# Up products and the second layer's projections in f32r high and low parts, q's inverse norm in the exponential's scale

**Trace summary.** One profiled execution on the slowest core, in us unless ns is written; L12 is line 12 of the kernel. 1 busy time (PEld: TensorE's weight loads), 2 busy tenths in 40 slices (PEclk: granted clock), 3 DMA queues, 4 the chain that ended last, 5 costly groups with the idle time before them and its releaser, 6 DMA issues.

```text
span 210.0 us, 6262 instructions; the slowest of 8 cores (208.9 to 210.0 us)
## 1 busy us (share of the span) xinstructions
PE 201.3 (96%) x2118; PEld 141.8 (68%) x2118; DVE 148.5 (71%) x407; ACT 163.1 (78%) x532; POOL 139.3 (66%) x180
## 2 busy tenths in 40 slices
PE   8999999999989999999999999999999999999991
PEld 2577753464566688877455888864757888788890
DVE  5757679999695878344498976337889456366775
ACT  2475659679999999999987897998799994971310
POOL 2559568999999898941259999114899954511222
PEclk9999999999999999999999999999999999999997
DMA  3799201330022210000004210002221000000001
GB/s 100 171 279 290 67 2 25 82 71 0 5 52 53 50 28 3 5 0 3 0 2 100 58 25 5 0 0 50 53 56 27 3 3 3 0 5 25 12 17 50
DMA packets 7716, 9.33 MB, mean 44 GB/s; under 512 B 841, under 2 KB 5380, under 8 KB 7684
## 3 DMA queue, kind: packets, MB, share of 16 engines
q1 hardware_dynamic: 7528, 8.86, 16.4%
q10 hardware_dynamic: 156, 0.07, 0.1%
HBM read 4.73 MB, written 0.52 MB: 25 GB/s over the span
## 4 chain that ended last, share of the span: by engine, by line
PE 68%; ACT 14%; DVE 8%; issue 5%; POOL 3%; DVEq 0%; ACTq 0%; POOLq 0%
PE shared L561 17%; PE shared L668 7%; ACT probs L1057 6%; PE shared L861 6%; PE shared L875 5%; PE shared L846 5%; PE shared L730 5%; PE shared L839 5%; PE shared L566 3%; PE shared L683 3%; PE shared L700 2%; PE shared L827 2%; PE shared L697 1%; ACT qT L887 1%; ACT probsT L887 1%
## 5 line engine op out<-in xcount | busy, mean ns | idle before, releaser
L561 PE MATMUL shared<-wqkv_s,hM 128*128 128x512 f32 x96 | 46.0, 607 | 0.2 <-DVE hM L1114 0.2
L1057 ACT ACTIVATE probs<-shared,nmx 128x128 f32<-128x128 f32 x128 | 45.5, 397 | 0.6 <-DVE nmx L1280 0.4
L1375 POOL TENSOR_TENSOR rot<-rot,rs 128x512 f32<-128x512 f32 x32 | 40.4, 1276 | 8.2 <-DVE rs L1215 8.1
L1381 POOL TENSOR_TENSOR probs<-probs,rl 128x512 f32<-128x512 f32 x32 | 33.1, 1039 | 17.1 <-DVE rl L1287 17.1
L1400 POOL TENSOR_TENSOR rot<-rot,rnorm 128x512 f32<-128x512 f32 x32 | 33.0, 1045 | 5.2 <-ACT rnorm L981 5.0
L1057 ACT ACTIVATION_READ_ACCUMULATOR probs<-shared,nmx 128x1 f32 x128 | 30.4, 238 | 0.0
L561 PEld LDWEIGHTS shared<-wqkv_s,hM 128*128 128x128 f32 x96 | 16.1, 189 | 16.8 <-issue 6.8
L1214 DVE TENSOR_TENSOR rot<-shared,tab_c 128x512 f32<-128x512 f32 x32 | 21.9, 686 | 6.0 <-ACT sq L973 3.9
L1280 DVE TENSOR_REDUCE nmx<-shared 128x4 f32<-128x512 f32 x32 | 21.0, 683 | 4.0 <-PE shared L839 3.9
L668 PE MATMUL shared<-hnT,w_s 128*128 128x256 f32 x96 | 23.9, 385 | 0.0
L1215 DVE TENSOR_TENSOR rs<-shared,tab_s 128x512 f32<-128x512 f32 x32 | 21.8, 680 | 0.0
(11 more groups left out here) (144 smaller groups left out, 403.3 us busy)
## 6 DMA issues: line engine op xcount, KB each, us to landing
v_even<-v_odd SPq DMA_DIRECT2D x28, 128.0 KB, 2.3
wqkv_s<-in_L_ffn_wqkv_dram SPq DMA_DIRECT2D x2, 768.0 KB, 8.3
w_s<-in_L_ffn_w_dram SPq DMA_DIRECT2D x2, 341.0 KB
xin<-in_L_attn_x_dram SPq DMA_DIRECT2D x2, 256.0 KB, 3.3
ropes<-const_dram SPq DMA_DIRECT2D x1, 512.0 KB, 7.1
wo_s<-in_L_ffn_wo_dram SPq DMA_DIRECT2D x2, 256.0 KB, 7.3
out_dram<-xnew SPq DMA_DIRECT2D x8, 64.0 KB, 1.6
cst<-const_dram SPq DMA_DIRECT2D x1, 256.0 KB, 3.9
```

The costliest lines, as they stand in the source:

```text
L561: return mm(to, hM[z][:, m * P:(m + 1) * P], wqkv_s[:, layer, a * INNER:(a + 1) * INNER], start=True, stop=True)
L1057: last = activation(probs[:, (n - 1) % RING, h, :], bank("scores", z, layer, arg)[:, h * P:(h + 1) * P], ACT.Exp, bias=nmx[:, (n - 1) % RI ...
L1375: g.tensor_tensor(rot[:, slot, a, :], rot[:, slot, a, :], rs[:, slot, a, :], ALU.add).then_inc(s_rope_add, 1)
L1381: g.tensor_tensor(pair, pair, rl[:, (n - 1) % RING, :].unsqueeze(2).to_broadcast([P, 4, P]), ALU.mult).then_inc(s_p_norm, 1)
```

**Timings so far.**

| | before |
|---|---|
| time, two runs | 211.91 and 233.55 us (median 222.73) |
| profiled execution: its time | 211.91 us |
| profiled execution: span of the slowest core | 210.0 us (8 cores: 208.9 to 210.0) |
| granted TensorE clock, mean of a core | 0.993 to 1.000 |
| TensorE busy | 201.3 us, 96% (2118 matmul records) |
| ScalarE busy | 163.1 us, 78% |
| VectorE busy | 148.5 us, 71% |
| GpSimd busy | 139.3 us, 66% |
| chain that ended last, by engine | PE 68%, ACT 14%, DVE 8%, issue 5%, POOL 3% |
| projections (L561), up products (L668) | 46.0 and 23.9 us of TensorE |

**Computes.**

```python
def _layer(x, wqkv, qs, ksc, wo, lg, lb, w1, b1, w2, b2):
    h = shift_token(x)                      # features 64..127 come from the token before
    q, k, v = split(h @ wqkv)               # 8 heads of 64 each: 512 columns apiece
    q, k = rotary_xpos(l2norm(q) * qs, l2norm(k) * ksc)
    sim = einsum('bhwid,bhwjd->bhwij', q * 8, look_around(k))   # windows of 64, own and previous
    o = softmax(masked(sim)) @ look_around(v)
    x = x + o @ wo
    h = layernorm(shift_token(x)) * lg + lb
    a, g = split(h @ w1 + b1)               # 2 x 341 columns ("up")
    return x + (a * gelu(g)) @ w2 + b2      # "down"
```

**Change tried.**

- The up products of both layers, and the projections of the second layer, become three f32r products each: high part by high part, and the two mixed ones. A high part is a copy written as f32r, a low part the difference.
- New steps make these parts: w_hi (ScalarE) and w_lo (GpSimd) once for five weight parts (3,072 columns in all), h_hi (ScalarE) and h_lo (GpSimd) for the second layer's input in four halves of 256 columns, a second ln_affine activation (ScalarE) and hn_lo (GpSimd) for each of the eight halves of the MLP's input.
- q is no longer multiplied by its inverse norm (16 GpSimd operations of 128x512 fewer). The exponential takes the inverse norm as its scale, and a new step nmr on GpSimd multiplies each negated maximum by it (32 operations of 128x4).
- wo and down make all 128 output features in one product, in place of two products of 64 features with shifted inputs; the residual is added by two additions of 64 partitions, one of them shifted by a token, in place of one. oT and uT shrink to two slots.
- The first sequence's x is loaded in two halves. The warm-up products go from 35 to 30, at other places. All steps have a new order and new banks (lists left out).

```diff
-    ("wx_turn", 0, 0, 0): (14, 0), ("ssd_tok", 0, 0, 0): (2, 7), ("ssd_tok", 0, 0, 1): (2, 7),
-    ("ssd_seg", 1, 0, 1): (2, 36), ("turn_x", 0, 0, 0): (4, 36), ("ssd_y", 1, 0, 1): (1, 36),
-    ("turn_q", 0, 0, 0): (2, 52), ("proj", 0, 0, (2, 0)): (2, 52), ("turn_k", 0, 0, 1): (3, 52),
-    ("proj", 1, 0, (0, 0)): (3, 59)}
+    ("wx_turn", 0, 0, 0): (14, 0), ("ssd_seg", 0, 0, 0): (4, 15), ("ssd_off", 0, 0, 1): (1, 38),
+    ("ssd_y", 1, 0, 1): (4, 38), ("ssd_off", 1, 0, 1): (1, 38), ("proj", 0, 0, (2, 0)): (6, 47)}
...
-        oT = [sb(f"oT{z}", [P, INNER // P, T + 2]) for z in range(2)]
-        uT = [sb(f"uT{z}", [P, CHUNKS, T + 2]) for z in range(2)]
+        oT = sb("oT", [P, 2, INNER // P, P])
+        uT = sb("uT", [P, 2, CHUNKS, HT])
+        hT_hi = sb("hT_hi", [P, 2, HT], F32R)
+        hT_lo = sb("hT_lo", [P, 2, HT], F32R)
+        w1_hi, w1_lo = ([sb(f"w1_{part}0", [D, 2, CHUNKS * P], F32R)] for part in ("hi", "lo"))
...
+            def load(z, seq, of, loaded):
+                sp.dma_start(xin[z][:, of, :], x[seq].rearrange("(m p) d -> p m d", p=P)[:, of, :]).then_inc(loaded, 16)
+            for half in HALVES:
+                load(0, 0, slice(half.start, half.stop), s_loaded[0] if half is HALVES[0] else s_loaded_late)
             sp.dma_start(cst[:, 0:3 * P], const[:, 0:3 * P]).then_inc(s_ident, 16)
             sp.wait_ge(s_rows, N_ROWS)
-            load(1, 1)
+            load(1, 1, slice(0, BLK), s_loaded[1])
...
-            def project(to, a, z, layer, m):
-
-                return mm(to, hM[z][:, m * P:(m + 1) * P], wqkv_s[:, layer, a * INNER:(a + 1) * INNER], start=True, stop=True)
+            def project(count, to, a, z, layer, m):
+                if layer == 0:
+                    pe.wait_ge(s_x_lo, count.after("x_lo", z, 0, m // HB))
+                    pe.wait_ge(s_x_hi, count.after("x_hi", z, 0, m // HB))
+                    pe.wait_ge(s_wqkv[0], 16)
+                    return mm(to, hM[z][:, m * P:(m + 1) * P], wqkv_s[:, 0, a * INNER:(a + 1) * INNER], start=True, stop=True)
+                _, w_hi, w_lo = weight_part(layer, "qkv"[a])
+                h, of = m // HB, slice(m % HB * P, (m % HB + 1) * P)
+                pe.wait_ge(s_w_lo, count_weights(layer, "qkv"[a]))
+                pe.wait_ge(s_h_lo, count.after("h_lo", z, layer, h))
+                mm(to, hT_hi[:, h, of], w_hi, start=True, stop=False)
+                mm(to, hT_hi[:, h, of], w_lo, start=False, stop=False)
+                return mm(to, hT_lo[:, h, of], w_hi, start=False, stop=True)
...
                         h, j = arg
-                        pe.wait_ge(s_wmlp, N_WMLP)
-                        pe.wait_ge(s_setup, 1)
-                        at = count.after("ln_affine", z, layer, h)
-                        pe.wait_ge(s_ln_affine, at)
+                        pe.wait_ge(s_w_lo, count_weights(layer, "up"))
+                        at = count.after("hn_lo", z, layer, h)
+                        pe.wait_ge(s_hn_lo, at)
+                        _, w_hi, w_lo = weight_part(layer, "up")
+                        hi, lo = hnT_hi[:, at % 2, :], hnT_lo[:, at % 2, :]
                         of = slice(j * P, (j + 1) * P)
                         for n_side, side in enumerate((1, 0)):
-                            last = mm(to[:, n_side * HT:(n_side + 1) * HT], w1_s[:, layer, side, of], hnT[:, at % 2, :],
-                                      start=True, stop=True)
+                            part = to[:, n_side * HT:(n_side + 1) * HT]
+                            mm(part, w_hi[:, side, of], hi, start=True, stop=False)
+                            mm(part, w_hi[:, side, of], lo, start=False, stop=False)
+                            last = mm(part, w_lo[:, side, of], hi, start=False, stop=True)
                         last.then_inc(s_up, 1)
                     elif name == "down":
 
 
                         h = arg
-                        cols = HT + h
                         pe.wait_ge(s_wmlp, N_WMLP)
                         pe.wait_ge(s_fill, 1)
-                        pe.wait_ge(s_pads, 1)
                         pe.wait_ge(s_gate, count.after("gate", z, layer, (h, CHUNKS - 1)))
                         for j, size in enumerate(KS):
-                            for half in range(2):
-                                r, lo = half * (D // 2), HT * h + 1 - half
-                                last = mm(to[r:r + D // 2, 0:cols], w2_s[0:size, layer, j, r:r + D // 2],
-                                          uT[z][0:size, j, lo:lo + cols], start=j == 0, stop=j == CHUNKS - 1)
+                            last = mm(to[:, 0:HT], w2_s[0:size, layer, j, :], uT[0:size, (n - 1) % 2, j, :], start=j == 0,
+                                      stop=j == CHUNKS - 1)
...
                         pe.wait_ge(s_o_evac, count.nth("o_evac", n))
-                        m = arg
-                        cols = P + (m == BLK - 1)
                         for c in range(4):
-                            for half in range(2):
-                                r, lo = half * (D // 2), m * P + 1 - half
-                                last = mm(to[r:r + D // 2, 0:cols], wo_s[:, layer, c, r:r + D // 2], oT[z][:, c, lo:lo + cols],
-                                          start=c == 0, stop=c == 3)
+                            last = mm(to[:, 0:P], wo_s[:, layer, c, :], oT[:, n % 2, c, :], start=c == 0, stop=c == 3)
...
-                        activation(hnT[:, n % 2, :], bank("turn_hn", z, layer, arg)[:, 0:HT], ACT.Identity,
-                                   bias=lnb_s[:, layer:layer + 1], scale=lng_s[:, layer:layer + 1]).then_inc(s_ln_affine, 1)
+                        for to in (hnT_hi, hnT):
+                            last = activation(to[:, n % 2, :], bank("turn_hn", z, layer, arg)[:, 0:HT], ACT.Identity,
+                                              bias=lnb_s[:, layer:layer + 1], scale=lng_s[:, layer:layer + 1])
+                        last.then_inc(s_ln_affine, 1)
...
+                    elif name == "w_hi":
+                        if arg == "up":
+                            act.wait_ge(s_wmlp, N_WMLP)
+                            act.wait_ge(s_setup, 1)
+                        else:
+                            act.wait_ge(s_wqkv[layer], 16)
+                        if layer > 0:
+                            act.wait_ge(s_sn_lin, N_SSD)
+                        whole, w_hi, _ = weight_part(layer, arg)
+                        copy(w_hi, whole).then_inc(s_w_hi, 1)
+                    elif name == "h_hi":
+                        h = arg
+                        act.wait_ge(s_resid, count.after("resid", z, 0, h))
+                        if z > 0:
+                            act.wait_ge(s_proj, count.after("proj", z - 1, layer, (HB * h + HB - 1, 1)))
+                            act.wait_ge(s_proj_v, count.after("proj_v", z - 1, layer, HB * h + HB - 1))
+                        copy(hT_hi[:, h, :], hM[z][:, HT * h:HT * (h + 1)]).then_inc(s_h_hi, 1)
...
-                        act.wait_ge(s_smax, count.nth("smax", n))
+                        act.wait_ge(s_nmr, count.nth("nmr", n))
                         act.wait_ge(s_turn_p, count.nth("turn_p", n - RING))
                         act.wait_ge(s_p_rl, count.nth("p_rl", n - RING))
                         exponentials()
                         for h in range(4):
                             last = activation(probs[:, (n - 1) % RING, h, :], bank("scores", z, layer, arg)[:, h * P:(h + 1) * P], ACT.Exp,
-                                              bias=nmx[:, (n - 1) % RING, h:h + 1],
+                                              bias=nmxr[:, (n - 1) % RING, h:h + 1],
+                                              scale=rnorm[:, ((n + 1) // 2) % NORMS, 2 * h + arg[1]:2 * h + arg[1] + 1],
                                               accum_out=sums[:, (n - 1) % RING, h:h + 1])
...
+            def add_skewed(z, lo, cols, made):
+                for r in (0, D // 2):
+                    to = hM[z][r:r + D // 2, lo + (r > 0):lo + (r > 0) + cols]
+                    last = v.tensor_tensor(to, to, made[r:r + D // 2, 0:cols], ALU.add)
+                return last
...
-                        of = slice(m * P, (m + 1) * P + (m == BLK - 1))
-                        v.tensor_tensor(hM[z][:, of], hM[z][:, of], bank("wo", z, layer, m)[:, 0:of.stop - of.start],
-                                        ALU.add).then_inc(s_wo_add, 1)
+                        if layer == 0:
+                            dve.wait_ge(s_proj, count.after("proj", z, 0, (min(m + 1, BLK - 1), 1)))
+                            dve.wait_ge(s_proj_v, count.after("proj_v", z, 0, min(m + 1, BLK - 1)))
+                        else:
+                            dve.wait_ge(s_h_lo, count.after("h_lo", z, layer, min((m + 1) // HB, 1)))
+                        add_skewed(z, m * P, P, bank("wo", z, layer, m)).then_inc(s_wo_add, 1)
...
+                    elif name == "w_lo":
```

(142 more changed lines are left out.)

6 lines of the change are left out of this document (removed), and 90 rows, old and new, of tables (BANKS, ORDER).

**Forecast.** TensorE was taken to bound the kernel, ScalarE close behind. Of 13 us less TensorE about 9 are on the chain; about 3 come back from ScalarE and the later exponential, leaving 6: 211.9 becomes 206 us, range 199 to 215.

**After the run.** The edit cost 5.9% of the run time.

The changed kernel is slower: the ratio of its time to that of the kernel before is 1.0594, with a 95% interval of 1.0572 to 1.0615. The profiled execution took 224.35 us, before 211.91 us.

What follows compares the result with a forecast made beforehand.

Steps and rivals of the forecast that it cites:

- 9.4 us for the high parts: ScalarE's copies: weights 3.7 us, activation halves 5.7 us; about 6 us said to fall where ScalarE is already full.
- the fuller ScalarE and the later exponential: Loss expected from ScalarE's added copies and small multiplications between maximum and exponential: about 3 us come back.
- TensorE's saving: Up steps and projections save 10.6 us, wo 2.5 us, together 13 us; about 9 us of it on the chain.
- The quarter: Estimate that an f32r product takes a quarter of a float32 one, so three take 0.64 us instead of 0.86.
- the forecast of 0.86 us: A block's wo, 1.02 us before, should take 0.86 us as four whole products; 16 blocks save 2.5 us.
- GpSimd's low parts: Differences made on GpSimd, about 6.3 us for weights and 6.2 us for activations, against 16.7 us of scalings lost.
- The share of the chain: TensorE's 68% of the chain, used to put about 9 of its 13 us saving on the path.
- The strongest way to the other side: f32r products with weight loads in the open gain nothing, ScalarE's 6 us stay: about 217 us; slower by over 2%, 0.15.

**Why the prediction was wrong.**

The forecast was 206 us, 6 us faster, with 199 to 215 us as the range. The measured ratio is 1.0594, 224.6 against 212.2 us. Of these 12.5 us, 5 to 6 us are there on cores at full clock, and the exponential's new scale operand makes them. The other 7 us are a lower granted clock on some cores of the runs compared, whose cause stays open.

**The step that failed, and the main cause at full clock: the price of the exponential's new scale.** The prediction gave ScalarE 9.4 us for the high parts and let about 3 us come back from "the fuller ScalarE and the later exponential". It counted the exponential itself as unchanged. But a scale of one value per partition in place of a constant lengthens the step from one exponential to the next from 0.345 to 0.435 us, 128 times, 11.5 us. Such a scale of ones, put into the kernel before and nothing else, made a core take 219.6 us in place of 209.7 us. With the scale, and q's inverse norm with it, taken out of the changed kernel, a core at full clock took 204 us in place of 215.2 us. So without that operand the change is 6 us faster at full clock, the size forecast; the operand turns this into 5 to 6 us slower. In the one run of the changed kernel in which every core kept its clock it took 217.53 us, above the range. That the rest came out at the forecast's 6 us is in part luck: TensorE's saving was half of what was said, and the new order spared ScalarE 5.1 us that the forecast had not counted (both below).

**The second cause, on the path of the measured number, is the granted clock.** The prediction assumed full clock for both kernels. In the runs that are compared, the slowest cores of the changed kernel were at 0.86 in the mean (0.81 from 35 to 195 us) and took 222 us, 7 us more than its other cores; the profiled run of before, 211.91 us, had none. The two causes do not simply add. On cores at 0.86 the kernel without the scale took 219.6 to 220.9 us and the one with it 221.9 to 223.2 us, so with the clock as it was, most of the 12.5 us would have stayed without the operand. Like against like, the changed kernel loses 5 to 6 us at full clock and wins 9 us at 0.86 (222 against 231 us). This is no property of the f32r products: the changed kernel with float32 products has such cores as well, and the clock falls before the first f32r product. Neither is it one of the new kernel alone: on one chip the kernel before took 233 us in all eight runs, with cores at 0.86 that needed 230 to 232 us. Nor is it the chip alone: on another, the changed kernel with float32 products had such cores in all five runs and the kernel before in none of eight. Why some runs do it is not settled. The page "TensorE: Matmul & The Clock Gate" of the Trainium skill, section "Seeing it yourself", tells of a limit on peak current that sets the clock to 13/16, 0.8125, for a whole die. The 0.81 agrees with it. The whole die does not: in one run of the changed kernel two cores of a die were at 0.86 and the other two at 0.999 and 1.000.

**TensorE's gain: right in kind, half in size.** It was said that an f32r product takes a quarter of a float32 one, that three take 0.64 us, and that 48 such savings are 10.6 us. The quarter had no row behind it. Measured are 0.72 us for an up step and 0.78 to 0.80 us for a projection, against 0.86 us. A product of 256 columns takes 0.12 us from its start to the next one's, against 0.43 us, and one of 512 takes 0.24 us, against 0.86 us, but the first of three takes 0.33 us: 0.28 of a float32 product and more, in place of a quarter. That saves 24 times 0.14 us and 24 times 0.07 us, 5 us. On the path it was 2.6 us: so much slower was the kernel with float32 products, the scale taken out of both. wo came near the forecast of 0.86 us: a block's eight records take 0.89 us, before 1.02 us.

**Of the other new work, ScalarE's was priced nearly right and GpSimd's too low.** GpSimd's low parts took 16.1 us (3.8, 3.6, 5.8 and 2.9 us), where 12.5 us were forecast, and the 32 small multiplications, which had no price, 6.1 us, so that GpSimd is at 144.5 us where the forecast had it about 4 us below the 139.3 us before. Two of its groups on core 1 after follow. The chain of that core has one longer piece of GpSimd, 2.35 us, and it is none of the new steps.

```profile
L1482 POOL TENSOR_TENSOR nmxr<-nmx,rnorm 128x4 f32<-128x4 f32 x32 | 6.1, 201 | 3.2 <-DVE nmx L1347 3.2
L1420 POOL TENSOR_TENSOR hnT_lo<-hnT,hnT_hi 128x256 fp32r<-128x256 f32 x8 | 5.8, 730 | 7.1 <-ACT hnT L986 7.0
```

ScalarE's high parts were forecast with 3.7 us for the weights and took 2.0 and 1.7 us; those of the activations were forecast with 5.7 us and took 1.6 and 5.2 us. The new order left out four of ten table loads of ScalarE, 1.28 us each, 5.1 us that the prediction had not counted.

**The share of the chain was used as a weight, and it is a poor one.** The prediction took 68% of TensorE's saving and a small part of ScalarE's addition. The kernel before with a scale of ones shows that 11 us more on ScalarE cost 10 us, though ScalarE held 14% of the chain. Of the 5 us that float32 products add to TensorE, 1.8 us showed at full clock with the scale in the kernel and 2.6 us without it, though TensorE held 68% before.

**The strongest way to the other side** was said to be f32r products with no gain, at 217 us. The one run with all cores at full clock did come to 217.5 us, but that is luck: it came by another way, ScalarE's operand, and the f32r products did gain.

**What to carry to other kernels.**

Before folding a factor into an activation's scale, count the activations and look at who is full: here it took 16 multiplications of 1.05 us from GpSimd, which had room, and put 128 times 0.09 us on ScalarE, which had none. A kernel with two full engines is to be priced for both, whatever their shares of the chain: here 11 us more on ScalarE cost 10 us. And three f32r products in place of a float32 one saved 1.8 to 2.6 us at full clock but 9 us on cores at 0.86 in the mean, so a comparison of kernels on all cores needs the granted clock of each core beside its span.

**What the runs showed of the hardware.**

- A mean clock of 0.86 takes a core of the changed kernel from 215 to 222 us, one of the kernel before from 210 to 231 us. ScalarE's time hardly goes with it (busy for 175.5 us on a core at full clock, 178.0 us on one at 0.86), so the kernel that ScalarE bounds loses less.
- A second fall of the clock comes early and on single cores. In another timing of the unaltered changed kernel two of four runs had such a core, with a mean of 0.945 and 227 us, and two of seven of the kernel before (0.948 and 0.941, 220 and 221 us). On core 1 of such a run of the changed kernel, the first line is TensorE's idle time of 1.95 us for the masks, and the windows (stretch, its length, busy and records, granted clock, DMA share and GB/s) show the clock at 0.50, 1.2 GHz, behind it and until about 39 us. On core 0 of the same run the idle time at this place was 0.52 us and the clock stayed at 1.00.

```profile
12.90 0.35 PE L827 MATMUL shared<-dts,upto_a 128*128 128x2 f32 x2 [1.95 <-POOL masks_h L1390]
```
```profile
12.00:14.00 2.00, 1.09 (x9) 1.00 1.01 275
14.00:16.00 2.00, 2.00 (x14) 0.77 0.93 305
16.00:20.00 4.00, 4.00 (x19) 0.50 0.98 286
...
35.00:40.00 5.00, 5.00 (x20) 0.60 0.01 2
```
